# Gate rows behind each low part, four buffers of product rows, and the root of the middle stage on VectorE

**Profiler page.** One profiled execution on the slowest core, in us unless ns is written; L12 is line 12 of the kernel. 1 busy time (PEld: TensorE's weight loads), 2 busy tenths in 40 slices (PEclk: granted clock), 3 DMA queues, 4 the chain that ended last, 5 costly groups with the idle time before them and its releaser, 6 DMA issues. The chain is left out here.

```text
span 1905.4 us, 36528 instructions
## 1 busy us (share of the span) xinstructions
PE 1717.9 (90%) x14364; PEld 793.8 (42%) x14364; DVE 1613.4 (85%) x1997; ACT 1387.3 (73%) x2541; POOL 500.7 (26%) x564
## 2 busy tenths in 40 slices
PE   6886999999999999999999999999999650899985
PEld 3452333333333333333333333333333440788775
DVE  7868999999999999999999999999991572666664
ACT  4550688888888888888888888888889440555552
POOL 3541131112322212221000000000000177356555
PEclk8895899999999999999999999999999875899997
DMA  4557023432373252344214114100000134788984
GB/s 155 175 132 137 19 85 118 79 104 74 95 158 94 80 107 74 114 95 137 80 30 86 34 36 68 30 20 23 14 10 17 56 131 159 220 225 223 257 228 56
DMA packets 130357, 192.17 MB, mean 101 GB/s; under 512 B 21702, under 2 KB 98060, under 8 KB 125708
## 3 DMA queue, kind: packets, MB, share of 16 engines
q1 hardware_dynamic: 113708, 168.75, 31.8%
q0 software_dynamic: 16480, 21.11, 6.0%
HBM read 91.53 MB, written 93.29 MB: 97 GB/s over the span
## 5 line engine op out<-in xcount | busy, mean ns | idle before, releaser
L1273 DVE TENSOR_REDUCE small<-ps 128x2 f32<-128x1024 f32 x1024 | 1247.5, 1224 | 37.0 <-PE ps L723 32.1
L1021 ACT ACTIVATE t<-ps 128x512 f32<-128x512 f32 x1024 | 555.6, 595 | 81.7 <-PE ps L736 64.9
L1021 ACT ACTIVATE prob<-ps 128x512 f32<-128x512 f32 x1024 | 556.8, 597 | 72.7 <-PE ps L736 55.7
L736 PE MATMUL ps<-q,k 50*128 50x512 f32 x2048 | 533.3, 498 | 1.8 <-DMA q<-mrows 1.8
L723 PE MATMUL ps<-k,q 48*128 48x512 f32 x2048 | 440.1, 411 | 20.2 <-DVE small L1273 13.1
L736 PEld LDWEIGHTS ps<-q,k 50*128 50x128 f32 x2048 | 209.0, 183 | 429.2 <-ACT t L1021 198.5
L758 PE MATMUL ps<-t,vall 128*17 128x256 f32 x4096 | 321.7, 386 | 8.6 <-ACT t L1001 8.6
L758 PE MATMUL ps<-prob,vall 128*17 128x256 f32 x4096 | 320.7, 385 | 0.6 <-ACT prob L1021 0.6
L723 PEld LDWEIGHTS ps<-k,q 48*128 48x128 f32 x2048 | 210.8, 191 | 39.8 <-DVE small L1273 31.5
L1557 POOL CAST mparts<-small 128x8 fp32r<-128x8 f32 x64 | 10.5, 193 | 740.7 <-DVE small L1280 740.7
L1656 POOL DMA_INDIRECT out<-ys,hs x92 | 150.8, 1639 | 132.4 <-DVE ys L1475 82.2
(11 more groups left out here) (186 smaller groups left out, 1478.6 us busy)
## 6 DMA issues: line engine op xcount, KB each, us to landing
sorted_rows<-pad_row SPq DMA_DIRECT2D x72, 520.0 KB, 6.9
wx<-w_parts SPq DMA_DIRECT2D x23, 1538.0 KB
k<-k_parts SPq DMA_DIRECT2D x48, 256.0 KB, 9.2
q<-q_parts SPq DMA_DIRECT2D x192, 64.0 KB, 2.8
hs<-sorted_rows SPq DMA_DIRECT2D x23, 520.0 KB, 4.1
q_parts<-parts SPq DMA_DIRECT2D x16, 512.0 KB, 6.4
k_parts<-parts SPq DMA_DIRECT2D x16, 512.0 KB, 7.2
raw<-w SPq DMA_DIRECT2D x24, 256.0 KB
```

Of the source, the lines that this page charges most:

```text
L736: mm(bank_of(i, j), k6[h, n // CHUNKS % 2, r, k * P:(k + 1) * P], q6[h, n % 3, r, :], start=True, stop=True).then_inc(st_mm[j], 1)
L1021: nc.scalar.activation(prob[k % 2][:, 2 * r + j, :], bank_of(i, j), ACT.Exp, scale=HD ** -0.5).then_inc(exp_done, 1)
L1273: v.tensor_reduce(mx[n % 2][:, t, r, :, kb], pair_of(i), AX.X, ALU.max).then_inc(max_done, 1)
```

**Timings so far.**

- time, median of 3 runs: 1922.16 us (1913.98 to 1923.62)
- the profiled execution, its own time: 1907.28 us
- its span in the trace: 1905.4 us
- busy: TensorE, VectorE, ScalarE, GpSimd: 1717.9, 1613.4, 1387.3, 500.7 us
- granted clock of TensorE, mean: 0.942
- first send of sorted rows issued at: 1521.36 us
- last send of sorted rows issued at: 1614.33 us
- first product of layer 1 of the experts at: 1625.76 us

**Reference program.**

```python
x = x + ga * attention(layernorm(x) * (1 + ca) + sa)
h = layernorm(x) * (1 + cb) + sb
probs = softmax(h @ gate_w.T + gate_b)
_, topi = top_k(probs, 2)
cw = sum over k of one_hot(topi)[..., k, :] * probs[..., k]   # probs[..., 0] and probs[..., 1]
out = 0
for e in range(8):
    t = relu(h @ w1[e] + b1[e])
    t = relu(t @ w2[e] + b2[e])
    out = out + cw[..., e:e+1] * (t @ w3[e] + b3[e])
x = x + gb * out
```

**Change tried.**

- Experts: the weight of a slot's rows is worked out right behind the low part of its input, and the gate rows are made one at a time, one behind each subtraction of a hidden low part. The product rows `ys` stand in four buffers (in the space of `xs`, free by then), the token numbers are copied out of the loaded rows, and the next load of rows waits for the transposes and for that copy in place of the scattered products.
- Middle stage: VectorE works out the reciprocal root itself, from a seed by the number's bits and three Newton steps; ScalarE no longer takes a square root there. The shift of the rows of sequence 0 moves from GpSimd to VectorE. The projection of chunk c + 2 follows the gate of chunk c.

```diff
@@ -220,6 +220,8 @@
         z_tile = [[t3v[:, 2 * n + b].rearrange("p (t f) -> p t f", f=H) for b in range(B)] for n in range(2)]
 
         hc_t = [hc_all[:, b] for b in range(B)]
+        ys = xs[:, 0].rearrange("p (n t) f -> p n t f", t=SUBS)
+        tokx = t3[:, 6 * SLOT:6 * SLOT + 4 * SUBS].bitcast(u32).rearrange("p (n t) -> p n t", t=SUBS)
         h_full = t3[:, 0:2 * SLOT].rearrange("p (n s) -> p n s", n=2)
         gb_rows = t3[:, 2 * SLOT:2 * SLOT + B * SUBS * H].rearrange("p (b t f) -> p b t f", b=B, f=H)
         prob = [t3[:, 0:QUAD * CHUNK].rearrange("p (j s) -> p j s", j=QUAD), prob1[:, :, :]]
@@ -618,7 +620,8 @@
                 row = sp.value_load(slot_row[0:1, s:s + 1], min_val=0, max_val=SORTED - SLOT)
                 if s >= 4:
 
-                    sp.wait_ge(added[s % 2], added_to(s - 4))
+                    sp.wait_ge(t_mm, s - 3)
+                    sp.wait_ge(wsel_ready, 3 * (s - 3))
                 sp.dma_start(hs[:, s % 4, :, :], sorted_rows[ds(row, SLOT), :].rearrange("(t p) f -> p t f", p=P)
                              ).then_inc(hs_in[s % 4], 16)
 
@@ -835,10 +838,11 @@
                 last.then_inc(rank_mm, 1)
 
             project_out(0)
+            project_out(1)
             for c in range(CHUNKS):
-                if c + 1 < CHUNKS:
-                    project_out(c + 1)
                 back(c)
+                if c + 2 < CHUNKS:
+                    project_out(c + 2)
                 rank(c)
 
 
@@ -1029,10 +1033,6 @@
 
             act.wait_ge(xr_done, STILES)
 
-            def third_root(c):
-                act.wait_ge(var_ready, c + (2 * CHUNKS + 1))
-                nc.scalar.activation(std, var, ACT.Sqrt).then_inc(std_ready, 1)
-
             def second_centred(c):
                 act.wait_ge(nmr_ready, CHUNKS + c + 1)
                 if c == 1:
@@ -1067,12 +1067,9 @@
                 act.wait_ge(logits_less, c + 1)
                 nc.scalar.activation(gate_p, gate_p, ACT.Exp).then_inc(gate_exp, 1)
 
-            third_root(0)
             for c in range(CHUNKS):
                 second_centred(c)
                 gate_in(c)
-                if c + 1 < CHUNKS:
-                    third_root(c + 1)
                 gate_exponent(c)
 
 
@@ -1323,13 +1320,12 @@
                 for t in range(B * TILES):
                     last = v.bn_aggr(mv[:, t, :], stats[:, t, :])
                 step(last)
-                v.tensor_scalar(var, mv[:, :, 1], EPS, None, ALU.add).then_inc(var_ready, 1)
-                dve.wait_ge(std_ready, c + (2 * CHUNKS + 1))
-                step(v.reciprocal(rstd, std))
-                step(v.tensor_tensor(std, rstd, rstd, ALU.mult))
-                step(v.tensor_tensor(std, std, var, ALU.mult))
-                step(v.tensor_scalar(std, std, -0.5, 1.5, ALU.mult, ALU.add))
-                step(v.tensor_tensor(rstd, rstd, std, ALU.mult))
+                step(v.tensor_scalar(var, mv[:, :, 1], EPS, None, ALU.add))
+                step(v.tensor_scalar(rstd.bitcast(i32), var.bitcast(i32), -0.5, RSQRT_SEED, ALU.mult, ALU.add))
+                for _ in range(3):
+                    step(v.tensor_tensor(std, rstd, rstd, ALU.mult))
+                    step(v.scalar_tensor_tensor(std, std, -0.5, var, ALU.mult, ALU.mult))
+                    step(v.scalar_tensor_tensor(rstd, std, 1.5, rstd, ALU.add, ALU.mult))
                 v.scalar_tensor_tensor(nmr, mv[:, :, 0], -1.0, rstd, ALU.mult, ALU.mult).then_inc(nmr_ready, 1)
 
             def rows_of(c, b):
@@ -1337,7 +1333,9 @@
 
             def shift_rows(c):
                 dve.wait_ge(hrow_mul, (c + 1) * B)
-                v.tensor_tensor(rows_of(c, 1), rows_of(c, 1), on_two(mod2[:, 1, 0], TILES), ALU.add).then_inc(rows_shifted, 1)
+                for b in range(B):
+                    last = v.tensor_tensor(rows_of(c, b), rows_of(c, b), on_two(mod2[:, b, 0], TILES), ALU.add)
+                last.then_inc(rows_shifted, 1)
 
             def modulate_rows(c):
                 if c > 1:
@@ -1439,40 +1437,47 @@
                     v.tensor_tensor(ht_l[:, b, k, :], ps[:, 2 * b + k, 0:SLOT], ht_h[:, b, k, :].bitcast(f32),
                                     ALU.subtract).then_inc(ht_low, 1)
 
-            def hidden(s, l):
-                b = s % 2
-                for fo in range(KC):
-                    j = hidden_at(s, l, fo)
-                    dve.wait_ge(relu_out, j + 1)
-                    v.tensor_tensor(hid_l[:, l, b, fo, :], h_full[:, j % 2, :], hid_h[:, l, b, fo, :].bitcast(f32),
-                                    ALU.subtract).then_inc(low_out, 1)
+            def hidden(s, l, fo):
+                b, j = s % 2, hidden_at(s, l, fo)
+                dve.wait_ge(relu_out, j + 1)
+                v.tensor_tensor(hid_l[:, l, b, fo, :], h_full[:, j % 2, :], hid_h[:, l, b, fo, :].bitcast(f32),
+                                ALU.subtract).then_inc(low_out, 1)
 
             def weight_of(s):
 
                 dve.wait_ge(hs_in[s % 4], (s // 4 + 1) * 16)
                 tags = hs[:, s % 4]
                 w, second = wsel[:, s % 2], in_b1[:, s % 2]
+                if s >= 2:
+                    dve.wait_ge(y_out, (s - 1) * UNITS)
                 v.scalar_tensor_tensor(w, tags[:, :, R_FIRST], slot_e[:, s:s + 1], tags[:, :, R_DIFF], ALU.is_equal,
                                        ALU.mult)
                 v.tensor_scalar(second, tags[:, :, R_TOK].bitcast(u32), float(S), None, ALU.is_ge).then_inc(wsel_ready, 1)
-                dve.wait_ge(wsel_ready, 2 * s + 1)
+                if s >= 4:
+                    dve.wait_ge(added[s % 2], added_to(s - 4))
+                v.tensor_copy(tokx[:, s % 4, :], tags[:, :, R_TOK].bitcast(u32)).then_inc(wsel_ready, 1)
+                dve.wait_ge(wsel_ready, 3 * s + 2)
                 v.tensor_tensor(w, w, tags[:, :, R_SECOND], ALU.add).then_inc(wsel_ready, 1)
-                for t in range(SUBS):
-                    last = v.scalar_tensor_tensor(gb_rows[:, s % 2, t], mod2[:, 1, 0], second[:, t:t + 1], mod[:, 0, M_GB],
-                                                  ALU.mult, ALU.add)
-                last.then_inc(gb_ready, 1)
+
+            def gate_row(s, t):
+                if t == 0:
+                    dve.wait_ge(wsel_ready, 3 * s + 3)
+                v.scalar_tensor_tensor(gb_rows[:, s % 2, t], mod2[:, 1, 0], in_b1[:, s % 2, t:t + 1], mod[:, 0, M_GB],
+                                       ALU.mult, ALU.add).then_inc(gb_ready, 1)
 
             def leave(s):
 
                 b = s % 2
-                dve.wait_ge(wsel_ready, 2 * s + 2)
-                dve.wait_ge(gb_ready, s + 1)
-                if s >= 2:
-                    dve.wait_ge(added[b], added_to(s - 2))
+                dve.wait_ge(wsel_ready, 3 * s + 3)
+                dve.wait_ge(gb_ready, (s + 1) * SUBS)
+                if s == 0:
+                    dve.wait_ge(x_out, 16 * B * CHUNKS)
+                if s >= 4:
+                    dve.wait_ge(added[b], added_to(s - 4))
                 for u in range(UNITS):
                     dve.wait_ge(l3_mm, s * UNITS + u + 1)
                     for t in (2 * u, 2 * u + 1):
-                        last = v.scalar_tensor_tensor(ys[:, b, t, :], ps[:, 4 + 2 * b + u, (t % 2) * H:(t % 2 + 1) * H],
+                        last = v.scalar_tensor_tensor(ys[:, s % 4, t, :], ps[:, 4 + 2 * b + u, (t % 2) * H:(t % 2 + 1) * H],
                                                       wsel[:, b, t:t + 1], gb_rows[:, b, t], ALU.mult, ALU.mult)
                     last.then_inc(y_out, 1)
 
@@ -1480,17 +1485,24 @@
             step(v.tensor_tensor(mod2[:, 1, 0], mod[:, 1, M_GB], mod[:, 0, M_GB], ALU.subtract))
             for s in range(2):
                 low(s)
+                weight_of(s)
             for i in range(ROUNDS):
                 for l in range(2):
+                    given = 0
                     for s in slots_of(i):
-                        hidden(s, l)
-                    if l == 0:
-                        for s in slots_of(i):
-                            weight_of(s)
+                        for fo in range(KC):
+                            hidden(s, l, fo)
+                            if 2 * i + l < SLOTS:
+                                gate_row(2 * i + l, given)
+                                given += 1
+                    if 2 * i + l < SLOTS:
+                        for t in range(given, SUBS):
+                            gate_row(2 * i + l, t)
                 for s in slots_of(i):
                     leave(s)
                     if s + 2 < SLOTS:
                         low(s + 2)
+                        weight_of(s + 2)
 
 
         @block.gpsimd
@@ -1625,10 +1637,8 @@
 
             def send_rows(c):
                 pool.wait_ge(hrow_mul, c * B + 1)
-                r = hrow[:, c % 2, :, 0:H].rearrange("p (t b) f -> p b t f", b=B)[:, 0]
-                g.tensor_tensor(r, r, on_two(mod2[:, 0, 0], TILES), ALU.add).then_inc(rows_ready, 1)
```

(9 more changed lines are left out.)

**After the run.** New time over old: 0.9889, so faster.

The changed kernel takes 1893.99 us (median of 4 runs, 1893.43 to 1894.93); the kernel before took 1920.21 us in the runs that stand beside it (4 runs, 1913.98 to 1923.62). The ratio is 0.9889 (95% interval 0.9866 to 0.9912): faster by 1.1%, or 21.3 us. The two medians by themselves lie further apart, 26.2 us (a quotient of 0.9863, just outside that interval), so the size of the gain is known to some 5 us only.

What follows compares the result with a forecast made beforehand. GpSimd was taken to pace the middle stage; in the expert stage TensorE was busy 41.5 of 45 us per two rounds, transfers limiting rounds to about 20.5 us. Gains of 6, 12 and 6 us sum to 24: 1898 us, range 1887 to 1910.

Steps and rivals of the forecast that it cites:

- 6 in the middle stage: Between attention and experts: shift off GpSimd's queue and earlier indices, less about 2 us given back, gain 6 us.
- 12 for gate rows that no longer hold up the low parts: Expert stage, last layer's wait for low parts: gate rows spread out give back some 1.1 us a round, 12 us.
- 6 for product buffers and row loads: Expert stage: four product buffers and row loads not waiting for scattered products remove most longer rounds, 6 us.
- 1.1 us a round: Expert stage: expected back per round from spreading the gate rows, the low part then waiting for ScalarE alone.
- The floor of 20.5 us a round: Expert stage: transfers, busy 0.84 to 0.88 of the time, keep rounds from shrinking much below 20.5 us.
- The way to be slower that the prediction named: Late indices and rows as VectorE carries shift, token copies, scatter waits: 1 us a round, 3 a chunk, 1945 us; slower 0.03.
- 2 forecast: Middle stage: about 2 us given back because first indices come later, from one more shift and more small steps.
- 8.3 forecast: Middle stage: 2.4 us from each of three gaps between chunks, about 7 us, plus 1.3 us waiting for indices.
- The 1.29 us that GpSimd waited for the indices: Middle stage, ahead of chunk 1: projections ahead and root without ScalarE should bring indices earlier, gaining 1.3 us.

**Why the prediction was right on the whole, and wrong in how it split the gain.**

The forecast was 1898 us in a range of 1887 to 1910; the kernel took 1893.99 us against 1920.21 before. The middle stage is counted here from the last join of attention to the landing of the last sorted rows, the expert stage from there to the end. The forecast's sum was a gain of 24 us: 6 in the middle stage, and 18 in the expert stage, of which 12 for gate rows that no longer hold up the low parts and 6 for product buffers and row loads. The traces show 4.3 and 16.5 us.

**The main cause: two waits in the expert stage that stand in for one another, and that the change takes away together.** Before, TensorE waited 23.6 us in the stage for hidden low parts, 19.4 us of it (1.7 to 1.8 us in each of eleven rounds) because VectorE made eight gate rows in one piece (38.4 us over twelve rounds, 3.2 us each) ahead of the second layer's low parts; the other 4.2 us are in the last round, which has a single slot, and no run removed them. The second limit hardly showed, 4.2 us of waits for rows: a slot's rows were loaded only when the products of four slots earlier had been scattered and added. With the gate rows spread out alone, the first wait fell to 4.2 us and the second rose to 22.7 us: the stage took 289.3 us as against 288.6. With the buffers and early loads alone the second wait fell to 0.4 us and the first stayed at 25.0: 287.1 us. With both, 271.4 us without the new middle stage and 272.1 us with it. The rounds show it too. The windows below (columns: length, busy time and count of TensorE, its weight loads, VectorE, ScalarE and GpSimd, then granted clock, DMA share, GB/s) are ten rounds each, from the start of the third slot's transposes to that of the 23rd's: before, with the gate rows alone, with the buffers and early loads alone, and with the whole change.

```profile
1643.11:1870.79 227.68, 205.77 (x1203) 180.94 (x1201) 152.96 (x340) 123.20 (x200) 132.05 (x81) 0.96 0.85 223
1646.15:1872.86 226.71, 204.27 (x1203) 180.77 (x1202) 156.56 (x341) 123.20 (x200) 129.36 (x80) 0.95 0.85 224
1645.32:1870.71 225.39, 206.39 (x1203) 182.32 (x1202) 154.29 (x360) 123.19 (x200) 130.12 (x80) 0.95 0.83 225
1644.65:1854.52 209.87, 199.54 (x1202) 176.42 (x1201) 155.50 (x361) 123.04 (x200) 127.83 (x80) 0.98 0.88 241
```

A round took 22.8 us on average before, 22.7 and 22.5 with one half of the expert part, and 21.0 with both: two limits of nearly the same length, of which taking away one leaves the other.

**The step that failed** is the sum of two terms for the expert stage, 12 us for the gate rows and 6 us for the buffers, each as if it would come by itself. By the traces the gate rows gained -0.7 us alone and 15.7 us where the buffers were there already (287.1 to 271.4 us); the buffers and early loads gained 1.5 us alone and 17.9 us where the gate rows were spread out already (289.3 to 271.4 us). Neither 12 nor 6 was measured in either order; that their total came near (18 forecast, 16.5 measured) is in part luck. The wait for rows was priced at what it cost under the old rounds, when the gate rows had been hiding it: rounds of 21.5 us and more give the scatter its time, and rounds of 19.4 us, which the gate rows alone would allow, do not (one such round ran in that kernel, and TensorE then waited for rows seven times, 0.86 to 7.50 us each).

**Within the buffers and row loads both parts count.** With the old row loads put back into the changed kernel, the stage took 289.2 us, with 23.0 us of waits for rows. With two product buffers in place of four, and the early loads kept, it took 282.9 us, since VectorE then waited 23.8 us for the scatter before it could write products. In each case the wait for the scatter came back at the buffer that was set free late again.

**The gate rows' own term was mis-sized on the low side, once the buffers are there.** 1.1 us a round was forecast, with a wait for ScalarE left over. In the changed kernel the wait of 1.7 to 1.8 us is gone from all eleven rounds that had it (in total the last layer's wait went from 21.5 to 2.1 us), and undisturbed rounds went from 21.5 us to 19.5 us, with no gap of TensorE left in them. The clock adds to it. In five of the ten rounds before, TensorE was busy for 21.2 to 21.4 us at a mean granted clock of 0.93; in the other five for 19.8 to 20.0 us at 1.00. In rounds of the first kind the clock was 0.51 to 0.64 over the last 3 us or so of the last layer, behind the wait for the low parts (0.51 is near the level of 1.2 GHz throughout); in the others it stayed at 1.00 there, behind waits of the same length, and why it fell in just those five the trace does not show. One such fall before (the wait in TensorE's timeline, and a window 2 us on):

```profile
1708.12 0.39 PE L850 MATMUL ps<-wx,hid_h 128*128 128x256 f32 x1 [1.77 <-DVE hid_l L1447]
1710.00:1713.00 3.00, 3.00 (x16) 3.00 (x16) 0.94 (x3) 0.00 (x0) 1.20 (x1) 0.51 0.23 81
```

The last layer's products took 307 ns on average before and take 287 ns after, and TensorE's busy time in the stage fell from 242.1 to 233.3 us with the same 1380 records.

**The floor of 20.5 us a round, put down to transfers, was not there.** The shares that it was read from do not give it (the transfers were busy 0.88 of 45 us, which is 39.6 us, or 19.8 us a round), and after the change seven of the ten rounds took 19.4 to 19.8 us. In four of these seven the transfers were busy only 0.65 to 0.83 of the time while TensorE was busy throughout, so there it is TensorE's own work that sets the length.

**What does hold rounds back is the scatter.** The other three rounds took 21.2, 26.2 and 26.0 us. In each VectorE waited for scattered products (2.74, 5.57 and 5.98 us) before it could overwrite the four copies of the token numbers, and TensorE then waited at the second layer (1.4, 4.2 and 4.7 us). In the two longest the clock fell as well: TensorE was busy for 22.0 and 21.3 us in place of 19.5, at 0.87 and 0.93. The way to be slower that the prediction named, VectorE waiting for scatters in the middle of a round, was thus real, 10.3 us of TensorE's waits, but the waits that the change removed were larger. That more copies of the token numbers would take these three rounds to 19.5 us is likely by this, but no run shows it.

**The middle stage gave 4.3 us where 6 were forecast.** The first send came 18.9 us after the last join in place of 16.0, 2.9 us later (2 forecast): the second shift on VectorE ends 2.2 us later after the join than the one shift did, and the root's small steps take 2.3 us in place of 1.6. From the first send to the last landing it took 88.2 us in place of 95.4, 7.2 us less (8.3 forecast). The middle stage alone, in the kernel before, gave the same 4.5 us.

**A reason for the late indices that the prediction did not see**: ahead of chunk 1 the indices were late because of the shift itself. VectorE's timeline before, the product of ranks and choices in chunk 0 and in chunk 1:

```profile
1519.62 0.29 DVE L1387 TENSOR_TENSOR gm<-gm 128x128 f32<-128x128 f32 x1
...
1542.27 3.19 DVE L1387 TENSOR_TENSOR gm<-gm 128x128 f32<-128x128 f32 x1
```

The same operation took 3.19 us beside GpSimd's shift (1542.94, 2.36 us) and ended just after it; with no shift beside it, it took 0.29 us. It was so in the three other runs with the shift on GpSimd (3.17, 3.11 and 3.09 us in chunk 1), and in the changed kernel it took 0.29 us in every chunk. By the recorded times the operation started 0.67 us ahead of the shift; what held it in that first stretch the trace does not show. The Trainium skill, "SBUF — State Buffer", section "Who interferes with whom", says that a VectorE instruction with two inputs in SBUF contends with a GpSimd instruction that reads SBUF; this trace agrees, with 2.9 us beside that sentence. The 1.29 us that GpSimd waited for the indices there are thus put down to its own work: 2.9 us earlier, the indices would have been ready before the shift ended. Moving the shift to VectorE removes both.

**What stays open.** By the medians each half of the expert part alone gained 4.2 to 4.3 us (by the intervals 0.6 to 8), where the single traces show -0.7 and 1.5. And the changed kernel with the old row loads gained 13.8 us by its ratio, where the middle stage's 4.5 us is all that its trace shows against the trace of before (its expert stage took 289.2 us as against 288.6). The profiled execution of before (1907.28 us) was faster than any timed run of it (the lowest took 1912.14 us), so single traces understate gains over it by some us. Whether that lies in attention or partly in the expert stage, one trace can't tell. That both halves are needed does not hang on it: together they gained 17.5 us by the ratio (11.7 to 23.0), against 8.5 us as the sum of what each gained alone.

**What to carry to other kernels.**

A wait that is small in the profile may be small only because another wait gives it time: before two gains are added up, ask what the shortened round would run into next, by the time that each buffer's release needs (here: from writing the products to their landing), not by the idle time that it shows today. Test two such parts alone and together; each alone may show nothing. And compare traces from a point behind which the change acts, not by spans.

**What the runs showed of the hardware that was not expected.**

- The length of the attention stage differs from run to run, and goes with the clock granted to TensorE early on. Between 200 and 250 us the mean granted clock was 0.92 in the profile before and 0.79 after (TensorE had run at 0.50 in the 50 us ahead of that in both), and the last join came at 1505.34 and 1513.78 us. In the six other runs, with 0.76 to 0.88 in that stretch, it came between 1508.68 and 1515.57 us.
- A wait of TensorE can cost more than itself. With the gate rows alone, behind a wait of 7.50 us for rows the granted clock was 0.59 over the next 7.5 us, and the transposes of a slot took 1.97 us where they take 1.04 us at the full clock.
- A row load that starts early takes longer: 10.2 us from issue to landing (median, after) against 4.1 us before, for the same 520 KB, and the scattered additions 7.6 us against 5.9 us. In the four runs with early loads the medians were 9.9 to 10.4 and 7.5 to 7.6 us, in the four with late loads 4.1 to 4.6 and 5.6 to 6.1 us. The early loads are issued 1.8 to 2.2 us behind a load of weights of 1538 KB (from 1632 us on; before, 4.6 to 11.8 us behind), which is the likely reason but was not tested. The longer row load costs TensorE nothing, as it is issued a round ahead: past the entry it waited 0.4 us for rows.
